# Running the sixteen blocks from loops on TensorE, ScalarE and VectorE instead of written-out code

## The chip, the cores and the metric

The kernel runs on one NeuronCore of a Trainium2 chip. TensorE (PE) multiplies matrices and has a separate queue for loading weights (PEld in the profile); VectorE (DVE), ScalarE (ACT) and GpSimd (POOL) do elementwise work; SyncE (SP) issues the DMA transfers. Each engine has its own list of instructions, and they meet only at semaphores. The metric is the time of one execution on the device in microseconds, the median of several runs.

## The reference

The input is x of shape (2, 2048, 512). After a layer norm without parameters two branches are computed and added to x:

```python
xn = _layernorm(x)
x  = x + attn(xn) + ffn(xn)

# attn, a Mamba2-like scan
z, xc, B, C, dt = split(xn @ in_proj_w)              # 512 -> 1024+1024+64+64+16
v = silu(causal_conv1d(xc, conv_weight, conv_bias))  # 4 taps, 16 heads of 64
k, q = elu(B) + 1, elu(C) + 1
a = exp(-softplus(dt + dt_bias) * exp(A_log))
y = ssd_chunked(q, k, v, a) + D * v                  # a recurrent state per head along the sequence
y = rmsnorm(y) * norm_scale * silu(z)
return y @ out_proj_w                                # 1024 -> 512

# ffn
h = fwht(xn * SU_ug) / 64                            # Walsh-Hadamard transform
up, gate = h @ W_up.T * ..., h @ W_gate.T * ...      # 512 -> 2048 each
h = fwht(silu(gate) * up * SU_dp) / 64
return h @ W_down.T * ...                            # 2048 -> 512
```

## The kernel before

A first stage of some 160 us prepares the weights once: it folds the Hadamard transforms into them, scales them by powers of two and splits each into a high and a low half of 16 bits. Every large product is then three matmuls (high by high, high by low, low by high).

The main part treats 16 blocks of 256 tokens, 8 for each of the 2 sequences (NBLOCKS = 16, NBLK = 8, NT = 2 tiles of 128). The engines don't share a program. Each has a list of steps for one block, written out by hand: PE_STEPS, ACT_STEPS, DVE_STEPS, POOL_STEPS, SP_STEPS. `body(i)` of an engine walks its list for block i, and each step first waits for its semaphores, then issues its work. The steps which matter here:

- On PE: `bc` (L912 by way of `products`, like all large matmuls) projects xn to B, C and dt; `xp`, `z` are the other projections; `F0` to `F15` the up and gate products of a column group; `D0` to `D15` the down products, each waiting for `h_ready`; `int`, `itr`, `st` the products of the scan; `O0`, `O1` the output projection. The block ends D12 O0 D13 D14 st11 D15 O1, and the next begins with bc, xp0, xp1.
- On ACT: `elu` (L1053) computes exponentials of bc's result, `F` (L1063) the SiLU of the gate, `H` (L1069) the high half of h, `de` (L1118) the decays.
- On DVE: `bc` (L1203 to L1210) reads PE's first bank; `cv` (L1232) are the convolution taps; `F` (L1239) multiplies up and gate; `L` (L1243) makes the low half of h and with it raises `h_ready`; `dec` (L1265) and `ml` (L1270) prepare the matrices for itr; `int` (L1279, L1283), `itr` (L1288) and `st` (L1297) read the scan's banks; `ssq` (L1310 and the square root at L221 to L230) belongs to the RMS norm; `xl` writes the low half of the next block's xn. `dec` and `itr` begin with `dve.drain()`, which waits until the engine's earlier instructions have finished.
- On SP: `turn_x` (L265, L266) transposes the next block's xn by DMA; `xT_loaded` counts its transfers, and PE's bc waits for it. `csT` goes to DRAM (cs_rows) and comes back spread over the partitions.

Results of PE go through a ring of four PSUM banks. The semaphores only count up, so that a target depends on the block: a wait for the ring reads

```python
dve.wait_ge(ring_filled, (i + 1) * NR + filled(s))
```

and others have the same form with other counts per block (16 for the column groups, 4, 8, 2). With a Python number i the target is a constant in the instruction. With the counter of a hardware loop it is computed in registers of the engine. SP and POOL work so already: SP's `body(0, 1, first=True)` is written out, then `sp.Fori(0, NBLOCKS - 2)` runs the middle 14 blocks; POOL has all 16 in a `Fori`. PE, ACT and DVE have 16 copies of their body, one behind the other.

At the start of each sequence DVE's `start_sequence()` drains and clears the state and the halo of the convolution. The first DVE block leaves out the step `fin`, which adds up the block before.

Of the kernel before, what the change touches and what calls it, by code (L numbers as in the profile page):

```python
# [24 lines left out]
NBLK = SEQ // TB  # L25
NBLOCKS = BATCH * NBLK
# [114 lines left out]
def program(nc, u, in_w, conv_w, conv_b, a_log, dt_bias, d_param, norm_scale, out_w,  # L141
# [10 lines left out]
    with ctx:  # L152
# [115 lines left out]
        with ExitStack() as prep:  # L268
# [410 lines left out]
            def _(pe):  # L679
# [7 lines left out]
                for step in PREP_PE:  # L687
# [6 lines left out]
                    elif k == "nb":  # L694
                        if n >= 1:
                            pe.wait_ge(norms_taken, n)
                        for m, (src, _) in enumerate(NORM_BLOCKS[n], PIECE[n]):
                            pe.wait_ge(piece_squared, m + 1)
                            w = src.shape[-1]
                            nc.tensor.matmul(banks[6][:, 0:w], ones16[:, :], square[m % 8][:, 0:w],  # L700
                                             start=m == PIECE[n], stop=m == PIECE[n + 1] - 1).then_inc(piece_summed, 1)
# [191 lines left out]
        def _(pe):  # L893
# [113 lines left out]
                                 first=False, last=not down_closes(c)).then_inc(acc_filled, 1)  # L1007

            pe.sem_inc(ring_filled, NR)
            for i in range(NBLOCKS):  # L1010
                body(i)

        @block.scalar
        def _(act):
# [132 lines left out]
                        act.wait_ge(dve_emptied, (i + 1) * NR_DVE + emptied("itr11"))  # L1147
                        high_xn(act, i, at[0])

            for i in range(NBLOCKS):  # L1150
                body(i)

        @block.gpsimd
        def _(pool):
# [33 lines left out]
        def _(dve):  # L1188
# [146 lines left out]
            def final_sum(i):  # L1335
                dve.wait_ge(res_loaded, i * 16)
                dve.wait_ge(h_used, (i + 1) * KF)
                for j in range(NT):
                    dve.wait_ge(acc_filled, (i - 1) * NT + j + 1)
                    nc.vector.scalar_tensor_tensor(res[:, j, :], acc[j][:, :], S_OUT, res[:, j, :], ALU.mult, ALU.add).then_inc(out_ready, 1)  # L1340
                dve.wait_ge(out_ready, i * NT)
                dve.sem_inc(acc_emptied, 1)
# [4 lines left out]
            def start_sequence():  # L1347
                dve.drain()
                nc.vector.memset(state[:, :], 0.0)
                nc.vector.memset(stateK[:, :], 0.0)  # L1350
                nc.vector.memset(halo[:, :, :], 0.0)
                dve.drain()

            nc.vector.memset(q_low[:, :, :], 0.0)
            start_sequence()
            for i in range(NBLOCKS):
                if i == NBLK:
                    start_sequence()
                body(i, first=i == 0)
            final_sum(NBLOCKS)  # L1360


# [22 lines left out]
```

## Time and profile before

| | us |
|---|---|
| median of 3 runs | 1849.29 |
| lowest, highest | 1848.79, 1850.3 |
| the profiled execution | 1849.29 |
| its span (first to last recorded instruction) | 1847.2 |
| granted TensorE clock, mean share of full speed | 0.996 |

| engine | busy us | share of the span | instructions |
|---|---|---|---|
| PE, matmuls | 1794.1 | 97% | 13746 |
| PEld, weight loads | 1241.8 | 67% | 13746 |
| DVE | 1383.8 | 75% | 2859 |
| ACT | 1224.6 | 66% | 2582 |
| POOL | 307.7 | 17% | 270 |

Busy time counts an engine's work, not its register, branch, semaphore and DMA-issuing instructions. Times of a row are microseconds. In a timeline a row is: start, duration, engine, line, operation, output and input by name, shape and type, number of instructions joined, and in brackets the idle time before it with what ended it. In a group of instructions the numbers behind the bar are busy us, mean ns of one, and the idle time before them with its releasers.

### The profile page before, as it was taken

How to read it: one execution, taken by the hardware profiler on the slowest of the kernel's cores; microseconds unless marked ns; L12 is line 12 of the kernel's file. 1: busy time of each engine (PE TensorE's matmuls, PEld its weight loads, DVE VectorE, ACT ScalarE, POOL GpSimd, SP SyncE). 2: the span in 40 equal slices, each digit the busy share in tenths (PEclk: the TensorE clock that was granted, in tenths of full speed). 3: DMA queues.
4: the chain of work that ended last, by engine and by line, in shares of the span. 5: the costliest groups of instructions: out<-in, count | busy, mean ns of one | idle time of the engine just before them, and what ended most of it. 6: DMA issues, size and time to landing. Idle time of an engine off the chain costs nothing.

```text
span 1847.2 us, 37874 instructions
## 1 busy us (share of the span) xinstructions
PE 1794.1 (97%) x13746; PEld 1241.8 (67%) x13746; DVE 1383.8 (75%) x2859; ACT 1224.6 (66%) x2582; POOL 307.7 (17%) x270
## 2 busy tenths in 40 slices
PE   4878999999999999999999999999999999999998
PEld 2336667576766768676766758677666757676675
DVE  6987867869586877858586877958686776958686
ACT  7967848576574848566584847666584857667483
POOL 0000212213030212203021221203021220303021
PEclk9999999999999999999999999999999999999999
DMA  8221223121312223131312322131322213131232
GB/s 326 69 69 49 56 58 81 32 82 38 81 47 62 77 47 76 41 78 41 89 47 58 81 45 76 36 77 47 86 53 58 81 34 75 43 81 47 65 75 58
DMA packets 217573, 125.68 MB, mean 68 GB/s; under 512 B 179662, under 2 KB 180790, under 8 KB 216886
## 3 DMA queue, kind: packets, MB, share of 16 engines
q1 hardware_dynamic: 216870, 122.30, 25.1%
q8 instruction: 109, 1.79, 0.4%
q10 hardware_dynamic: 528, 1.05, 0.2%
q14 instruction: 66, 0.54, 0.1%
HBM read 72.18 MB, written 8.65 MB: 44 GB/s over the span
## 4 chain that ended last, share of the span: by engine, by line
PE 90%; DVE 5%; ACT 1%; DMA 1%; issue 1%; SPq 1%; DVEq 1%; ACTq 0%
PE bank L912 88%; DVE wug L624 1%; DVE wi L666 1%; DMA wi<-n_L_attn_out_proj_w_dram 1%; PE bank L728 1%; PE bank L729 0%; DVE big L509 0%; ACT big L460 0%; DVE wo L675 0%; ACT wi L432 0%; SPq L873 0%; PE bank L717 0%; DVE wd L509 0%; DVE big L510 0%; ACT wi L464 0%
## 5 line engine op out<-in xcount | busy, mean ns | idle before, releaser
L912 PE MATMUL bank<-pair,wug 128*128 128x256 f16 x6144 | 699.8, 273 | 0.0
L912 PEld LDWEIGHTS bank<-pair,wug 128*128 128x128 f16 x6144 | 596.2, 98 | 90.4 <-issue 3.4
L912 PE MATMUL bank<-wd,h 128*128 128x512 f16 x1536 | 360.3, 379 | 0.0
L1185 POOL TENSOR_TENSOR state<-state,dec 128x512 f32<-128x512 f32 x64 | 87.5, 1377 | 1066.3 <-ACT neg L1100 805.7
L912 PEld LDWEIGHTS bank<-wd,h 128*128 128x128 f16 x1536 | 149.2, 98 | 160.4 <-DVE h L1243 0.2
L1232 DVE SCALAR_TENSOR_TENSOR pair<-pair,conv 128x256 f32<-128x256 f32 x384 | 180.2, 514 | 79.0 <-ACT pair L1048 69.1
L912 PE MATMUL bank<-wi,pair 128*128 128x512 f16 (+1 forms) x1152 | 201.6, 330 | 3.1 <-DVEq L1345 3.1
L912 PE MATMUL bank<-pair,wi 128*128 128x256 f16 x1536 | 173.1, 273 | 0.0
L912 PEld LDWEIGHTS bank<-wi,pair 128*128 128x128 f16 x1152 | 101.4, 99 | 98.1 <-issue 3.9
L1114 ACT ACTIVATE Mx<-Mx,cs_own 128x128 f32<-128x128 f32 x512 | 162.2, 388 | 7.6 <-DMA Mx<-cs_rows 7.4
L912 PEld LDWEIGHTS bank<-pair,wi 128*128 128x128 f16 x1536 | 150.0, 98 | 17.0
L1173 POOL TENSOR_TENSOR pair<-v 128x512 f32<-128x512 f16 x64 | 79.5, 1242 | 429.4 <-DMA v<-pair 381.4
L1265 DVE TENSOR_TENSOR Mx<-Mx,Gm 128x512 f32<-128x512 f32 x128 | 99.6, 778 | 32.3 <-ACT Mx L1118 22.5
L1063 ACT ACTIVATE pair<-bank,gate_scale 128x256 f32<-128x256 f32 x128 | 60.4, 472 | 92.1 <-PE bank L912 68.2
L1092 ACT ACTIVATE stateK<-state 128x512 f16<-128x512 f32 x64 | 39.7, 620 | 90.0 <-DVE state L1297 90.0
L1297 DVE SCALAR_TENSOR_TENSOR state<-bank,state 128x512 f32<-128x512 f32 x64 | 44.0, 687 | 72.6 <-PE bank L912 72.2
L1063 ACT ACTIVATE tg<-bank,gate_scale 128x256 f32<-128x256 f32 x128 | 59.9, 468 | 49.7 <-PE bank L912 48.8
L1239 DVE SCALAR_TENSOR_TENSOR tg<-tg,h_scale,bank 128x256 f32<-128x256 f32 x128 | 60.9, 476 | 37.8 <-ACT tg L1063 34.2
L1270 DVE TENSOR_TENSOR Mx<-Mx 128x512 f16<-128x512 f32 x96 | 77.2, 804 | 12.7 <-ACT Mx L1129 10.6
L1118 ACT ACTIVATE Mx<-Mx 128x512 f32<-128x512 f32 x128 | 80.6, 630 | 8.1
L912 PE MATMUL bank<-wo,yT 128*128 128x512 f16 x384 | 85.5, 379 | 0.0
L912 PE MATMUL bank<-wo,Mx 128*128 128x512 f16 x384 | 85.5, 379 | 0.0
(253 smaller groups left out, 2717.0 us busy)
## 6 DMA issues: line engine op xcount, KB each, us to landing
Mx<-cs_rows SPq DMA_DIRECT2D x128, 256.0 KB, 3.6
pair<-in_L_attn_u_dram SPq DMA_DIRECT2D x17, 512.0 KB, 3.6
Mx<-in_L_attn_u_dram SPq DMA_DIRECT2D x16, 512.0 KB, 3.7
out_dram<-Mx SPq DMA_DIRECT2D x16, 512.0 KB, 2.8
big<-in_L_ffn_W_down_dram SPq DMA_DIRECT2D x2, 2048.0 KB, 17.8
wug<-in_L_attn_in_proj_w_dram SPq DMA_DIRECT2D x2, 2048.0 KB, 13.4
pair<-in_L_ffn_W_gate_dram SPq DMA_DIRECT2D x4, 1024.0 KB, 5.3
pair<-in_L_ffn_W_up_dram SPq DMA_DIRECT2D x3, 1024.0 KB, 16.6
```

What stands on the lines that cost most here:

```text
L912: ins = nc.tensor.matmul(out, lhsT, rhs, start=first and n == 0, stop=last and n == len(pairs) - 1)
L1063: nc.scalar.activation(tg[c % 2][:, :], ug[c % 2][:, 0:TB], ACT.Silu, scale=gate_scale[:, c:c + 1]).then_inc(gate_ready, 1)
L1092: nc.scalar.activation(stateK[:, hf * 512:(hf + 1) * 512], state[:, hf * 512:(hf + 1) * 512], ACT.Copy, scale=1.0 / LOW).then_inc(state_hi ...
L1114: nc.scalar.activation(M[q][:, n, :], M[q][:, n, :], ACT.Relu, scale=-1.0, bias=cs_own[:, c, 4 * q + n:4 * q + n + 1])
L1118: nc.scalar.activation(M[q][:, :, :], M[q][:, :, :], ACT.Exp, scale=-1.0).then_inc(M_exp, 1)
L1173: pool.tensor_tensor(by_tile(vd[:, :]), v16[:, 4 * hf:4 * hf + 4, c, 0, :], v16[:, 4 * hf:4 * hf + 4, c, 1, :], ALU.add)
L1185: pool.tensor_tensor(half, half, bcast(dec3[:, 2, c, 8 * hf:8 * hf + 8], HD), ALU.mult).then_inc(state_faded, 1)
L1232: ins = nc.vector.scalar_tensor_tensor(cv[n % 2][:, c, :], x[:, c, j:j + TB], conv[:, CX * j + t:CX * j + t + 1], cv[n % 2][:, c, :], ALU. ...
L1239: nc.vector.scalar_tensor_tensor(tg[c % 2][:, :], tg[c % 2][:, :], h_scale[:, c:c + 1], ug[c % 2][:, TB:2 * TB], ALU.mult, ALU.mult).then_ ...
L1265: nc.vector.tensor_tensor(M[q][:, :, :], M[q][:, :, :], Gm[:, c, :].unsqueeze(1).to_broadcast([P, 4, P]), ALU.mult).then_inc(M_whole, 1)
L1270: nc.vector.tensor_tensor(M_lo[q], M[q][:, :, :], M_hi[q], ALU.subtract).then_inc(M_ready, 1)
L1297: nc.vector.scalar_tensor_tensor(half, o[:, :], 1.0 / PEAK, half, ALU.mult, ALU.add).then_inc(dve_emptied, 1)
```

## The change

PE runs a loop of eight turns with two blocks in each; ACT a loop of sixteen turns with one block; DVE writes out block 0, loops over blocks 1 to 7, starts the second sequence and loops over blocks 8 to 15. The steps, their order and the semaphores are the same.

```diff
@@ -1007,8 +1007,9 @@
             pe.sem_inc(ring_filled, NR)
-            for i in range(NBLOCKS):
-                body(i)
+            with pe.Fori(0, NBLOCKS // 2) as j:
+                body(j * 2)
+                body(j * 2 + 1)
@@ -1147,8 +1148,8 @@
-            for i in range(NBLOCKS):
-                body(i)
+            with act.Fori(0, NBLOCKS) as j:
+                body(j)
@@ -1353,10 +1354,12 @@
             nc.vector.memset(q_low[:, :, :], 0.0)
             start_sequence()
-            for i in range(NBLOCKS):
-                if i == NBLK:
-                    start_sequence()
-                body(i, first=i == 0)
+            body(0, first=True)
+            with dve.Fori(0, NBLK - 1) as j:
+                body(j + 1)
+            start_sequence()
+            with dve.Fori(0, NBLK) as j:
+                body(j + NBLK)
             final_sum(NBLOCKS)
```

In the changed kernel all lines behind PE's loop are one higher. Its program has register operations between the instructions. On DVE, in the stretch of the steps dec12 dec13 F10 F11 int10, stood before (h is the hidden group, pair a name for several buffers, Mx the decay matrices):

```order
L1270 TENSOR_TENSOR Mx<-Mx 128x512 [waits M_high]
L1265 TENSOR_TENSOR Mx<-Mx,Gm 128x512 [waits M_exp] x2
L1239 SCALAR_TENSOR_TENSOR pair<-pair,h_scale,bank 128x256 [waits gate_ready]
L1239 SCALAR_TENSOR_TENSOR tg<-tg,h_scale,bank 128x256 [waits gate_ready]
L1279 TENSOR_TENSOR pair<-bank,dec 128x512 [waits ring_filled,act_emptied]
L1283 SCALAR_TENSOR_TENSOR pair<-pair,scal 128x512 [waits vd_ready]
```

and now stands, in the loop's body:

```order
L1271 TENSOR_TENSOR Mx<-Mx 128x512 [waits M_high]
L1265 REGISTER_ALU
L1266 TENSOR_TENSOR Mx<-Mx,Gm 128x512 [waits M_exp]
L1265 REGISTER_ALU
L1266 TENSOR_TENSOR Mx<-Mx,Gm 128x512 [waits M_exp]
L1239 REGISTER_ALU
L1240 SCALAR_TENSOR_TENSOR pair<-pair,h_scale,bank 128x256 [waits gate_ready]
L1239 REGISTER_ALU
L1240 SCALAR_TENSOR_TENSOR tg<-tg,h_scale,bank 128x256 [waits gate_ready]
L1196 REGISTER_ALU [waits act_emptied]
L1280 TENSOR_TENSOR pair<-bank,dec 128x512 [waits ring_filled]
L1284 SCALAR_TENSOR_TENSOR pair<-pair,scal 128x512 [waits vd_ready]
```

A new wait target mostly has an operation of its own ahead of the instruction (L1271 and L1284 take one that was computed earlier); a drain (not listed) stands ahead of each L1265 operation. On PE the block began before with:

```order
L912 MATMUL bank<-wi,pair 128x144 [waits prepared,dve_emptied,xT_loaded]
L912 MATMUL bank<-wi,pair 128x144 x23
L912 MATMUL bank<-pair,wi 128x256 [waits act_emptied]
L912 MATMUL bank<-pair,wi 128x256 x23
```

and the loop's head is now (ISA is a fused register operation):

```order
L1010 UNCONDITIONAL_BRANCH [waits prepared]
L1010 ISA
L902 ISA [waits xT_loaded]
L912 MATMUL bank<-wi,pair 128x144 [waits dve_emptied]
L912 MATMUL bank<-wi,pair 128x144 x23
L902 ISA
```

The loop's end, behind O1 of the second block of a turn, is:

```order
L912 MATMUL bank<-wo,Mx 128x512 [waits yT_loaded1]
L912 MATMUL bank<-wo,Mx 128x512 x23
L1010 REGISTER_ALU
L1010 COMPARE_AND_BRANCH
```

PE's wait for the transposed xn has moved from the matmul to a register operation ahead of it, and a counter and a branch follow O1.

## Rows read from the trace of the kernel before

**Rows 1.** The page: busy time of the engines; shares of the chain that ended last.
```profile
PE 1794.1 (97%) x13746; PEld 1241.8 (67%) x13746; DVE 1383.8 (75%) x2859; ACT 1224.6 (66%) x2582; POOL 307.7 (17%) x270
...
PE 90%; DVE 5%; ACT 1%; DMA 1%; issue 1%; SPq 1%; DVEq 1%; ACTq 0%
```

**Rows 2.** The chain that ended last: start us, us, what; two blocks.
```profile
488.01 104.46 PE bank L912 x830
...
592.90 104.46 PE bank L912 x830
```

**Rows 3.** Busy us by stretch: stretch, PE, PEld, DVE, ACT, POOL, clock, DMA share, GB/s.
```profile
1527.00:1632.00 105.00, 105.00 (x837) 73.94 (x836) 78.75 (x162) 68.57 (x147) 18.74 (x16) 1.00 0.24 61
```

**Rows 4.** Groups of instructions by line, one group of weight loads, whole run.
```profile
L912 PEld LDWEIGHTS bank<-wi,pair 128*128 128x128 f16 x1152 | 101.4, 99 | 98.1 <-issue 3.9 <-DMA pair<-pair 0.3
```

**Rows 5.** Timeline of the boundary between two blocks, late in the run.
```profile
1626.52 5.06 PEld L912 LDWEIGHTS bank<-wo,Mx 128*128 128x128 f16 x24
...
1627.01 1.28 ACT L1053 ACT_TABLE_LOAD   x1
...
1631.86 1.52 PEld L912 LDWEIGHTS bank<-wi,pair 128*128 128x128 f16 x24 [0.28 <-DMA pair<-pair]
...
1633.61 0.48 DVE L1203 TENSOR_SCALAR raw<-bank,scal 128x256 f32<-128x256 f32 x1 [5.90 <-PE bank L912]
...
1634.95 0.44 ACT L1053 ACTIVATE neg<-neg 128x288 f32<-128x288 f32 x1 [6.65 <-DVE neg L1210]
```

**Rows 6.** Timeline: low half of h and PE's loads for D12, two blocks.
```profile
1194.77 0.43 DVE L1243 TENSOR_TENSOR h<-pair,h 128x256 f16<-128x256 f32 x1
...
1196.03 1.07 PEld L912 LDWEIGHTS bank<-wd,h 128*128 128x128 f16 x6
...
1615.08 0.43 DVE L1243 TENSOR_TENSOR h<-pair,h 128x256 f16<-128x256 f32 x1
...
1615.62 1.07 PEld L912 LDWEIGHTS bank<-wd,h 128*128 128x128 f16 x6
```

**Rows 7.** Timeline: PE's loads for D0, D1, D2 and the low half for D2.
```profile
1661.94 3.66 PEld L912 LDWEIGHTS bank<-wd,h 128*128 128x128 f16 x18
...
1663.66 0.42 DVE L1243 TENSOR_TENSOR h<-pair,h 128x256 f16<-128x256 f32 x1
```

**Rows 8.** SyncE's timeline: transposes of xn, first block, then a looped one.
```profile
261.23 1.26 SPq L266 DMA_TRANSPOSE pair<-pair  x1
262.60 1.20 SPq L265 DMA_TRANSPOSE pair<-pair  x1
...
1625.04 1.27 SPq L266 DMA_TRANSPOSE pair<-pair  x1
1626.49 1.19 SPq L265 DMA_TRANSPOSE pair<-pair  x1
```

**Rows 9.** DVE's timeline in the stretch that ends with D12's low half.
```profile
1167.41 0.69 DVE L1297 SCALAR_TENSOR_TENSOR state<-bank,state 128x512 f32<-128x512 f32 x1 [0.15 <-PE bank L912]
1168.02 0.27 DVE L1310 TENSOR_SCALAR pair<-ssq,scal 128x1 f32<-128x1 f32 x1
1168.36 0.15 DVE L221 TENSOR_SCALAR pair<-pair 128x1 int32<-128x1 int32 x1
1168.59 0.15 DVE L223 TENSOR_SCALAR pair<-pair 128x1 int32<-128x1 int32 x1
...
1188.78 0.75 DVE L1288 SCALAR_TENSOR_TENSOR v<-bank,scal,pair 128x512 f32<-128x512 f32 x1
1189.68 0.48 DVE L1239 SCALAR_TENSOR_TENSOR tg<-tg,h_scale,bank 128x256 f32<-128x256 f32 x1
```

**Rows 10.** Timeline of ACT in the first block.
```profile
166.35 0.44 ACT L1053 ACTIVATE neg<-neg 128x288 f32<-128x288 f32 x1 [6.84 <-DVE neg L1210]
```

**Rows 11.** The page: the DMA queue that brings 16 KB pieces of code.
```profile
q8 instruction: 109, 1.79, 0.4%
```

**Rows 12.** DMA issues: transfers, KB each, us from issue to landing.
```profile
Mx<-cs_rows SPq DMA_DIRECT2D x128, 256.0 KB, 3.6
...
cs_rows<-neg SPq DMA_DIRECT2D x16, 16.0 KB, 1.4
```

## The prediction

> **What bounds the kernel now.** I read the page first. TensorE is busy 97% of the span and carries 90% of the chain that ended last [rows 1]. The chain itself then shows the main part as one block after another: 830 matmuls of L912 from 488.01 and again from 592.90 [rows 2]. Their difference, 104.89 us, is the period of a block, and the piece of each that the chain counts as matmul is 104.46 us. The table of stretches confirms it from another side: in 105 us PE is busy 105.00 [rows 3]. So nothing any other engine does matters unless PE ends up waiting for it, and on PE itself nothing matters unless its queue runs dry.
>
> The weight-load side has room. It is busy 73.94 of those 105 us [rows 3], so it stands still 31 us per block behind the matmuls. The groups of instructions say how rarely PE waited: for the loads of 144- and 512-column products over the whole run 3.9 us of "issue" and 0.3 us for the transposed xn [rows 4]. There is next to nothing to gain.
>
> Last I read the block boundary and the tightest waits of PE. At the boundary PE runs O1, 24 loads in 5.06 us, then bc; DVE has by then stood 5.90 us and ACT 6.65 us, both waiting for the next block's first results [rows 5]. Inside the block the narrowest places are where PE waits for the low half of h that DVE writes at L1243. D12 starts its loads at 1615.62, 0.11 us after the low half ends (1615.08 + 0.43), in one block and at 1196.03, 0.83 us after it (1194.77 + 0.43), in another [rows 6]. D2 is the third group of six in a run of 18 loads, so its first stands 12 x 0.209 behind 1661.94, at 1664.45, and 0.37 us behind the end of h at 1664.08 [rows 7]. The pitch 0.209 is (3.66 - 0.10) / 17.
>
> **What the change adds.** No matmul, vector or activation instruction goes or comes but one table load. With the block number in a register, wait targets that were constants must be computed: about 47 register operations and 7 fused ones per block on PE, 52 and 11 on ACT, 54 and 8 on DVE. Many separate semaphore instructions go in exchange (PE 390 to 230 in the program, ACT 1130 to 857, DVE 263 to 128, over all blocks). And there are back-edges: 7 on PE, 15 on ACT, 6 + 7 on DVE.
>
> *One register operation.* The nearest row is SyncE, which already runs its middle blocks from a loop. Between L266 and the next L265 of turn_x it has 0.11 us in the peeled first block (262.60 - 261.23 - 1.26) and 0.18 us in the loop (1626.49 - 1625.04 - 1.27), so 0.07 us for one operation [rows 8]. On DVE no register operation runs before. What runs are drains and waits: 0.07 us lies between two dependent instructions with a drain (1168.36 - 1168.02 - 0.27), and 0.15 us where also semaphore instructions stand (1189.68 - 1188.78 - 0.75), so 0.08 us for these [rows 9]. SyncE's operation costs about as much as DVE's drain, and I take 0.09 us on DVE. The bounds: nothing (it issues while the instruction ahead runs) and 0.23 us, the pitch of DVE's shortest instruction (1168.59 - 1168.36) [rows 9].
>
> *DVE, exposed operations.* A register operation costs time only where it cannot run under the vector instruction ahead of it: behind a drain or a wait that really blocked. From DVE's last blocking wait for PE (the 0.15 us ahead of L1297 at 1167.41 [rows 9]) to the low half of h for D12 there are five such places: dec12, dec13, itr10, itr11 and F13, which stands behind the wait for y. Five by 0.09 is 0.45 us late. D12's slack runs from 0.11 to 0.83 us [rows 6]; spread evenly over that, 0.45 us late costs (0.45 - 0.11)^2 / (2 x 0.72) = 0.08 us a block, 1.2 us over 15 blocks. For D2 it is cv2, cv3 and L2, three by 0.09 = 0.27 us against 0.37 us [rows 7]: mostly hidden, I put 0.2 us in all. What follows D12 on DVE (xl0, xl1) is as late, and so are SyncE's transposes behind it. PE waited 0.28 us for one of them at this boundary already [rows 5] and, by the group's total of 0.3 us, at hardly any other [rows 4]: one block by about 0.5 us. Sum for DVE 1.9 us. By the lower bound it is 0; by the upper, 5 x 0.23 = 1.15 us late, 15 x (1.15 - 0.47) = 10.2 us at D12, 15 x (0.69 - 0.37) = 4.8 us at D2 and about 1 us at the boundary, 16 us.
>
> The Trainium skill bears on this price: the Vector Engine (DVE) Microarchitecture Reference, section 1.2, says that cheap sequencer instructions such as register arithmetic have a fast path on SyncE's sequencer alone and that on DVE each goes through the full dispatch. By that rule SyncE's 0.07 us is too low for DVE, and the sum would lie in rival C below.
>
> *PE's own operations.* Fully exposed they would be 54 x 0.07 = 3.8 us a block, 60 us in all. I take 0, because they stand one to three together between groups of 6 to 24 matmuls, and the load side idles 31 us a block [rows 3]; even all 3.8 us fit into that eight times.
>
> *ACT.* Between waits it has 68.57 busy us of 105 [rows 3] and stands 6.65 us at the boundary [rows 5]. 63 operations by 0.09 are 5.7 us a block at most, spread out. Value 0; if they delayed exponentials they would show at the same two places of PE, so they are inside DVE's upper bound. The table load that is added once, 1.28 us [rows 5], falls in the first block's wait of 6.84 us [rows 10]: 0.
>
> *Back-edges.* ACT and DVE branch back while they would stand 6.65 and 5.90 us [rows 5]; 0 unless one costs more than that. On PE the body of two blocks is about 3430 instructions, some 214 KB at 64 bytes. Code arrives in pieces: 109 pieces of 1.79 MB, 16 KB each, and a piece takes 0.4% x 16 x 1847 / 109 = 1.1 us on its engine [rows 11]. If the branch makes PE's sequencer wait for a piece, it waits for something like the landing of a small transfer: 1.4 us for 16 KB, 3.6 us for 256 KB [rows 12]. It is covered as far as the sequencer runs ahead of the array over O1's 24 loads, at most 5.06 us [rows 5]. I take 0 as its value; uncovered it is 7 x 1.4 = 10 to 7 x 3.6 = 25 us.
>
> **The sum.** 1.9 us on the profiled execution's own 1849.29 us (span 1847.2 and 2.1 around it), which is also the median of the runs: 1851.2 us, 0.1% more.
>
> **The rivals.**
> A. *The covers hold entirely.* Register operations issue under running instructions everywhere. For: SyncE's 0.07 is near nothing. Against: five stand behind drains. Time 1849.3. It falls in the same class as my forecast; measurements of this kernel cannot tell less than 0.2%, 3.7 us, from no change.
> B. *PE's back-edge starves the queue.* The point from which it decides: the time from branch to first instruction of the head exceeds the lead that PE's sequencer has at the end of O1. For: PE has no idle time to give, and with it 10 to 25 us go to 1859 to 1874. Against: 7 branches only, and 5.06 us of queued loads ahead if the lead is that large. If half is covered, 1853 to 1860. By the Trainium skill (Runtime: NRT & Kernel Launch, section Instruction fetch mechanics) a taken branch to a target outside the two pages then held makes the engine fetch the target's page before it goes on; a body of 214 KB is far outside, and the same section allows PE more room than others.
> C. *Register operations are dear on DVE.* From 0.13 us each: 0.65 late, (0.54)^2 / 1.44 = 0.20 us x 15 at D12 and 0.6 at the boundary, 3.6 us, 1853. At 0.18: 0.90 late, 15 x 0.43 + 15 x 0.17 + 0.9 = 10 us, 1859. At 0.23: 1865. For: DVE's shortest instruction has a pitch of 0.23. Against: its drains take 0.07.
> D. *Faster.* Fewer semaphore instructions let DVE and ACT deliver earlier. But PE's waits that this could remove are 0.28 us at a boundary [rows 5] and parts of an issue sum of 3.9 us [rows 4]: at most 1 us, which is no measurable gain; to be faster by 3.7 us something outside the main part would have to change, and nothing there does.
>
> **Chances.** My forecast with A: 0.51. B: 0.17. C: 0.27. D and anything else that helps: 0.05. So faster by over 0.2% 0.05, within 0.51, slower 0.44. The likeliest case alone spans 1849 to 1853. The range for 8 in 10 runs from 1848.6, just under the fastest run, to 1861.5, which takes in C up to 0.20 us per operation and B up to 1.7 us per back-edge.
>
> **What would show it.** For the sum: the groups give new idle time of PE's loads of wd put down to DVE h L1243, 1 to 2 us in all, and the chain keeps blocks of 105.0 us; gaps on DVE ahead of L1265 and L1288 (one line lower there) grow by some 0.09. For A these idle times stay below 0.5 us. For B: after every second block a gap on PE between O1 and bc, put to issue, and none in the odd ones. For C: the same rows as mine with 0.15 us and more per gap and a period near 105.5 us. Wrong altogether would be a period above 106 us in all blocks with PE's queue as the cause, since I have its own operations at nothing, or a shorter period than 104.89.

## The result and the profile after

The changed kernel takes 1880.82 us (median of 4 runs, 1877.95 to 1884.3), the kernel before 1849.8 us. The ratio is 1.0164, with a 95% interval of 1.0148 to 1.0179: 31 us slower, where 1851.2 was forecast and 1861.5 was the end of the range.

The page of the changed kernel: busy times, shares of the chain that ended last, four groups, the code queue.

```profile
PE 1808.6 (96%) x13745; PEld 1244.5 (66%) x13746; DVE 1387.9 (74%) x2859; ACT 1228.6 (65%) x2583; POOL 308.9 (16%) x270
...
PE 80%; DVE 10%; issue 3%; DVEq 2%; SPq 2%; ACT 1%; DMA 1%; ACTq 0%
...
L912 PEld LDWEIGHTS bank<-wd,h 128*128 128x128 f16 x1536 | 148.0, 98 | 165.4 <-DVE h L1244 5.1
...
L912 PE MATMUL bank<-pair,wi 128*128 128x256 f16 x1536 | 183.8, 282 | 18.9 <-issue 18.9
L912 PEld LDWEIGHTS bank<-pair,wi 128*128 128x128 f16 x1536 | 154.7, 101 | 41.9 <-issue 20.1
...
L1266 DVE TENSOR_TENSOR Mx<-Mx,Gm 128x512 f32<-128x512 f32 x128 | 111.6, 872 | 38.4 <-ACT Mx L1119 24.4
...
q8 instruction: 129, 2.11, 0.5%
```

The same lines of the kernel before:

```profile
L912 PEld LDWEIGHTS bank<-wd,h 128*128 128x128 f16 x1536 | 149.2, 98 | 160.4 <-DVE h L1243 0.2
...
L912 PE MATMUL bank<-pair,wi 128*128 128x256 f16 x1536 | 173.1, 273 | 0.0
...
L1265 DVE TENSOR_TENSOR Mx<-Mx,Gm 128x512 f32<-128x512 f32 x128 | 99.6, 778 | 32.3 <-ACT Mx L1118 22.5
```

The span grew by 36.1 us (1883.3 for 1847.2; this execution is at the long end of its runs). Three new items stand in these groups. The matmuls of xp waited 18.9 us for nothing the trace names ("issue"). The same matmuls took 10.7 us more while they ran (183.8 for 173.1). And the loads of the down product waited 5.1 us for DVE's low half of h, in place of 0.2. Together 34.5; the rest is the start of the main part, 1.6 us later here (163.5 us for 161.9) and between 2 us earlier and 2 us later in the kernels below, e7 apart.

The chain of [rows 2] now shows that the first two items come in one place of every second block:

```profile
806.89 9.56 PE bank L912 x71
816.89 104.59 PE bank L912 x830
...
1018.92 2.70 issue
1021.62 9.58 PE bank L912 x71
1031.64 104.51 PE bank L912 x830
```

The timeline of that boundary, which answers to [rows 5]:

```profile
1011.72 5.06 PEld L912 LDWEIGHTS bank<-wo,Mx 128*128 128x128 f16 x24
...
1016.12 0.41 SPq L857 DMA_DIRECT2D Mx<-in_L_attn_u_dram  x1
1017.14 1.49 PEld L912 LDWEIGHTS bank<-wi,pair 128*128 128x128 f16 x24 [0.35 <-issue]
...
1018.59 0.16 PEld L912 LDWEIGHTS bank<-pair,wi 128*128 128x128 f16 x2
...
1021.62 4.55 PE L912 MATMUL bank<-pair,wi 128*128 128x256 f16 x25 [2.70 <-issue]
1021.63 4.38 PEld L912 LDWEIGHTS bank<-pair,wi 128*128 128x128 f16 x25 [2.88 <-issue]
```

The gap isn't at the loop's head. All 24 matmuls of bc ran, two loads of xp0 were issued, and then PE had nothing for 2.9 us. Busy time by stretch tells what came behind it (columns as in [rows 3]: the clock is the third number from the end):

```profile
1010.00:1017.00 7.00, 7.00 (x34) 3.13 (x32) 3.47 (x6) 1.91 (x2) 0.00 (x0) 1.00 0.41 79
1018.90:1021.60 2.70, 0.02 (x1) 0.00 (x0) 2.38 (x6) 1.35 (x2) 0.00 (x0) 1.00 0.10 33
1021.60:1026.00 4.40, 4.38 (x25) 3.30 (x25) 1.21 (x6) 0.60 (x2) 0.00 (x0) 0.61 0.33 123
1026.00:1031.00 5.00, 5.00 (x48) 4.48 (x47) 2.56 (x6) 2.58 (x7) 0.00 (x0) 1.00 0.00 0
```

After 2.7 us of standing still the granted clock is 0.61 on average for 4.4 us: most of these 25 matmuls ran at the 1.2 GHz level, and they took 4.4 us where 25 of the next stretch take 2.6. So a turn costs 2.9 us of gap and up to 1.8 us of slow matmuls. The clock fell behind six of the seven gaps; behind the first, 2.9 us long too, it stayed.

The operations of the loop's line itself (name, count, duration in ns min/median/max), on PE, ACT and DVE:

```profile
L1010 PEldq COMPARE_BRANCH  x8: 83/3540/3869, 370.1 to 1873.0; - x8
...
L1151 ACTq COMPARE_BRANCH  x16: 40/45/54, 262.9 to 1871.4; - x16
...
L1358 DVEq COMPARE_BRANCH  x7: 50/56/67, 369.2 to 1012.4; - x7
```

A taken branch takes PE 3.5 us, and ACT and DVE, whose bodies are some 280 instructions, 0.05 us. PE's 3.5 us are nearly covered by O1's queued loads (0.35 us are left ahead of bc). A piece is what one transfer of queue q8 brings, 16 KB, and PE's some 27900 instructions (27492 loads and matmuls, 390 others) came in 109 of them before, so a piece is about 256 instructions; the head is the loop's first instruction, to which the branch leads. Theory 1 is that what isn't covered is the second piece of code, which would begin 54 instructions behind the head; the rival is that late work of ACT and DVE makes PE wait.

### The profile page after: what moved, and what is told of

Read it like the earlier page. It is cut to its first block, busy times and chain, and to the rows that moved or that the text cites. A ratio compares the mean times of both kernels' runs of the same rounds, so it can differ in the third digit from the quotient of the medians.

```text
span 1883.3 us, 40159 instructions
## 1 busy us (share of the span) xinstructions
PE 1808.6 (96%) x13745; PEld 1244.5 (66%) x13746; DVE 1387.9 (74%) x2859; ACT 1228.6 (65%) x2583; POOL 308.9 (16%) x270
## 4 chain that ended last, share of the span: by engine, by line
PE 80%; DVE 10%; issue 3%; DVEq 2%; SPq 2%; ACT 1%; DMA 1%; ACTq 0%
PE bank L912 78%; SPq L873 1%; DVE pair L228 1%; DVE pair L230 1%; DVEq L1287 1%; DVE wi L666 1%; DVEq L1312 1%; DVE v L1289 1%; DVE Mx L1271 1%; DVE wug L624 1%; PE bank L728 0%; PE bank L732 0%; DMA wi<-n_L_attn_out_proj_w_dram 0%; PE bank L729 0%; DVE pair L223 0%
## 5 line engine op out<-in xcount | busy, mean ns | idle before, releaser
L1186 POOL TENSOR_TENSOR state<-state,dec 128x512 f32<-128x512 f32 x64 | 80.0, 1260 | 1104.1 <-ACT neg L1101 830.7
L912 PE MATMUL bank<-pair,wi 128*128 128x256 f16 x1536 | 183.8, 282 | 18.9 <-issue 18.9
L912 PEld LDWEIGHTS bank<-pair,wi 128*128 128x128 f16 x1536 | 154.7, 101 | 41.9 <-issue 20.1
L1174 POOL TENSOR_TENSOR pair<-v 128x512 f32<-128x512 f16 x64 | 86.7, 1354 | 426.3 <-DMA v<-pair 377.1
L1266 DVE TENSOR_TENSOR Mx<-Mx,Gm 128x512 f32<-128x512 f32 x128 | 111.6, 872 | 38.4 <-ACT Mx L1119 24.4
L1271 DVE TENSOR_TENSOR Mx<-Mx 128x512 f16<-128x512 f32 x96 | 78.3, 815 | 10.8 <-ACT Mx L1130 9.1
```

The lines of the kernel that those rows point to most:

```text
L912: ins = nc.tensor.matmul(out, lhsT, rhs, start=first and n == 0, stop=last and n == len(pairs) - 1)
L1174: pool.tensor_tensor(by_tile(vd[:, :]), v16[:, 4 * hf:4 * hf + 4, c, 0, :], v16[:, 4 * hf:4 * hf + 4, c, 1, :], ALU.add)
L1186: pool.tensor_tensor(half, half, bcast(dec3[:, 2, c, 8 * hf:8 * hf + 8], HD), ALU.mult).then_inc(state_faded, 1)
L1266: nc.vector.tensor_tensor(M[q][:, :, :], M[q][:, :, :], Gm[:, c, :].unsqueeze(1).to_broadcast([P, 4, P]), ALU.mult).then_inc(M_whole, 1)
L1271: nc.vector.tensor_tensor(M_lo[q], M[q][:, :, :], M_hi[q], ALU.subtract).then_inc(M_ready, 1)
```

## The experiments

### Which engine's loop

```diff
 # e1_act_dve: PE
-            with pe.Fori(0, NBLOCKS // 2) as j:
-                body(j * 2)
-                body(j * 2 + 1)
+            for i in range(NBLOCKS):
+                body(i)
```

> PE stays written out as before; ACT and DVE run their loops. Theory 1 (PE's branch is the loss): in the changed kernel's trace PE loses some 4.4 us in xp0 behind each of 7 back-edges, about 29 us, and only 3.6 us at D12 and some of the 2.6 us at the other block boundaries come from late DVE work. So this kernel should take 1853 to 1856 us, with PE waiting 0.2 to 0.6 us per block for DVE h at D12 and no gap in xp0. Theory 2 (register operations on DVE and ACT delay everything and PE's gap behind bc is a wait for them): 1870 us or more, with the gaps of 2.7 us still there.

Measured: 1856.1 us, ratio 1.0038 (1.0025 to 1.005). Theory 1 stands: no gap; but 6.3 us of waits for h.

```diff
 # e2_pe_only: ACT and DVE as in the kernel before, PE's loop as changed
```

> Only PE runs its loop; ACT and DVE stay written out. Theory 1: the 2.7 us gaps put to issue in xp0 and the slower matmuls behind them are all there, D12 waits for nothing: 7 x 4.2 + 1.6 us at the start of the main part = 31 us, 1878 to 1882 us, since the terms of DVE fall behind a PE that is late anyway or are small. Theory 2: 1850 to 1856 us, no gaps.

Measured: 1864.53 us, ratio 1.0078 (1.0061 to 1.0095). The gaps are there, in xp0 behind the same second load, but only 13.6 us of them, and the clock fell behind just one: +14.5 us, half of what I expected:

```profile
L912 PEld LDWEIGHTS bank<-pair,wi 128*128 128x128 f16 x1536 | 150.5, 98 | 31.4 <-issue 13.6
```

The two parts (+6 and +14.5) don't add up to +31; the runs of the last section say why.

### Where the head lies

```diff
 # e3_pad58 (e7: 420, e8: 88 in place of 116; two of them make one instruction)
             def _(pe):
                 pe.wait_ge(consts_made, 4)
+                for _ in range(116):
+                    pe.wait_ge(consts_made, 4)
```

> The whole change, with 58 more semaphore waits that are already satisfied at the very start of PE's program (116 in the source, two to an instruction). They shift every later PE instruction by 58 places. The gap of 2.7 us comes 54 instructions behind the loop's first one. Theory 1a: that is the end of the 16 KB piece of code in which the head lies; the branch brings the head's piece alone, while O1 covers it, and the next piece is waited for. Shifted by 58 the head lies some 4 instructions into a piece and some 250 follow before the next one, 20 us of work: no gap in xp0, no clock loss, 1853 to 1858 us. Theory 1b: a fixed start-up cost of the branch or of the first computed waits, wherever the head lies: the gap stays at the same 54th instruction, 1878 to 1884 us.

Measured: 1855.0 us, ratio 1.0023 (1.0011 to 1.0034). 58 instructions that do nothing, 160 us ahead of the loop, take away 26 of the 31 us, 2.8 of them in shorter waits for h. The same boundary in e3:

```profile
1007.47 1.49 PEld L914 LDWEIGHTS bank<-wi,pair 128*128 128x128 f16 x24 [0.58 <-issue]
1008.93 5.18 PEld L914 LDWEIGHTS bank<-pair,wi 128*128 128x128 f16 x48
```

xp0 and xp1 run through. The branch still takes 3.9 us (median), so it isn't the branch as such.

> The same with 44: the head lies about 10 places ahead of the end of its piece, so 4 to 5 pairs of bc, 0.3 us of work. Theory 1a: the gap is inside bc and 1.3 us longer than in the changed kernel, 4.2 us on average, and bc and xp0 behind it run at the lower clock for a while: 7 x (4.2 + 1.5) = 40 us on top of e3's 1855, 1890 to 1900 us. Theory 1d: about as the changed kernel, 1880 us.

Measured: 1888.52 us, ratio 1.021 (1.0194 to 1.0225), a little less than expected. The gap moved to where the arithmetic puts it, behind the fourth load of bc:

```profile
1018.91 0.24 PEld L914 LDWEIGHTS bank<-wi,pair 128*128 128x128 f16 x4 [0.90 <-issue]
1023.20 1.93 PEld L914 LDWEIGHTS bank<-wi,pair 128*128 128x128 f16 x17 [4.05 <-issue]
```

> The whole change with 210 more satisfied waits at PE's start: the loop's head then lies about 100 places ahead of the end of its 16 KB piece, in place of 54. Theory 1a (only the head's piece comes with the branch, the next one arrives 4.3 to 4.7 us after bc starts): 24 loads of bc (1.5 us) and some 24 of xp0 (2.6 us) stand in the head's piece, 4.1 us of work; a gap of 0 to 0.6 us behind the 24th load of xp0, too short to change the clock: 1855 to 1859 us. Theory 1d (only a head right at the start of a piece avoids the fetch): the whole gap of about 2.9 us at that new place, 1875 us or more.

Measured: 1878.17 us, ratio 1.0155 (1.0139 to 1.0171). The time misses theory 1a and the trace hits it: the gap is behind the 24th load of xp0, 0.22 us long in this turn, and the group's issue waits over the whole run come to 0.2 us in place of 20.1.

```profile
1025.36 1.49 PEld L914 LDWEIGHTS bank<-wi,pair 128*128 128x128 f16 x24 [0.41 <-issue]
1026.82 2.56 PEld L914 LDWEIGHTS bank<-pair,wi 128*128 128x128 f16 x24
1029.60 2.52 PEld L914 LDWEIGHTS bank<-pair,wi 128*128 128x128 f16 x24 [0.22 <-issue]
```

Most of the missing time is the padding's own. Its waits took until 26.5 us, and the first matmul came at 26.72 us, where it is at 6.84 us before:

```profile
L682 PEldq EVENT_SEMAPHORE  x210: 51/51/51, 3.8 to 26.5; - x105
```

I had not priced 210 waits: (26.5 - 3.8) / 209 = 0.109 us each, 22.7 us. Part of it ran under a wait that was there before, and the main part began at 180.0 us, 18.2 us later than before; from there on e7 took 8.7 us more than the kernel before, where the changed kernel took 34.5 us more. Of these 8.7 us, 6.8 are new waits of the loads for h. 58 of the waits end near 10 us, 3 us beyond the 6.84, which the first stage absorbed (the main part began at 163.5 us, as in the changed kernel).

```diff
 # e4_one_per_turn
-            with pe.Fori(0, NBLOCKS // 2) as j:
-                body(j * 2)
-                body(j * 2 + 1)
+            with pe.Fori(0, NBLOCKS) as j:
+                body(j)
```

> The whole change, but PE's loop has one block in each of 16 turns: 15 back-edges in place of 7, body 1730 instructions or some 111 KB in place of 221 KB. Theory 1a without reuse of fetched code: the same gap at the same place in every block, 1880 + 8 x 4.4 = 1915 us, and as many 16 KB pieces of code on the queue as before. Theory 1c (a body of 111 KB can stay in PE's instruction memory, one of 221 KB cannot; the Trainium skill, Runtime: NRT & Kernel Launch, Instruction fetch mechanics, states 128 KB for PE): no gap in any block, far fewer than 129 pieces fetched, 1853 to 1858 us.

Measured: 1892.1 us, ratio 1.0223 (1.0199 to 1.0246). A body of 111 KB is fetched anew each turn too: 15 gaps, 31.1 us of them, and 145 pieces of code in place of 129. Theory 1c falls; the 1915 us of theory 1a were too much, as these gaps are 2.1 us on average and the clock fell behind six of them. The Trainium skill (Runtime: NRT & Kernel Launch, Instruction fetch mechanics) calls the instruction memory a FIFO and states 128 KiB for PE. This trace agrees that it doesn't serve as a cache: the code of a loop of 111 KB was brought again for every turn.

### DVE's part

In e1 the low half for D12 is late although no single register operation costs more than expected. The trace of DVE and POOL in the kernel before, and then in e1:

```profile
1166.56 0.69 DVE L1265 TENSOR_TENSOR Mx<-Mx,Gm 128x512 f32<-128x512 f32 x1
1166.62 1.54 POOL L1185 TENSOR_TENSOR state<-state,dec 128x512 f32<-128x512 f32 x1 [8.44 <-DVE stateK L1306]
```

```profile
1169.88 1.04 POOL L1185 TENSOR_TENSOR state<-state,dec 128x512 f32<-128x512 f32 x1 [8.46 <-DVE stateK L1306]
1169.90 1.57 DVE L1265 TENSOR_TENSOR Mx<-Mx,Gm 128x512 f32<-128x512 f32 x1 [0.16 <-issue]
```

This is dec11. Before, DVE starts 0.05 us ahead of POOL, takes 0.69 us, and POOL's operation is stretched to 1.54. In e1 the register operation behind the drain (0.16 us of issue in all) puts DVE 0.02 us behind POOL: POOL takes 1.04 and DVE 1.57. It is so in 15 of 16 blocks; the one exception is block 0, which is written out and has no register operation.

```diff
 # e5_early_wait_pad58 (beside the padding of e3; M_turns is a new
 # semaphore that nothing waits for, its increment carries the wait)
-                        dve.drain()
                         dve.wait_ge(M_exp, (i + 1) * 8 + 4 * c + q + 1)
+                        dve.sem_inc(M_turns, 1)
+                        dve.drain()
```

> The kernel of e3_pad58, but DVE's step dec waits for its exponentials (with the register operation for the target) on a semaphore instruction ahead of the drain in place of behind it, so that the operation runs under the instruction before. In e3 and in the changed kernel dec11 starts 0.02 us after POOL's L1185 of the same stretch and takes 1.5 us in 15 blocks of 16; in the kernel before it starts 0.05 us ahead of it and takes 0.69 us, with POOL's at 1.54 us in place of 1.07. Theory P (DVE and POOL share a port, the one that starts first makes the other wait, and the 0.07 us of a register operation behind the drain turns their order round): dec11 is back at 0.69 us, POOL's third L1185 at 1.54, the waits of PE at D12 fall from 1.3 us to below 0.6 in all, and the time from 1855 to 1852 to 1854 us. Theory Q (the sum of register operations on DVE makes the low half late, wherever they stand): dec11 stays long or D12 waits as long as in e3, 1855 us or more, since an instruction was added per dec.

Measured: 1853.4 us, ratio 1.0017 (1.0008 to 1.0026), or 3.0 us over the kernel before where e3 was 5.0 us over it. The groups show what was expected of theory P, in full: no wait for h is left, the 128 dec operations are at 775 ns again, POOL's at 1378 in place of 1260.

```profile
L914 PEld LDWEIGHTS bank<-wd,h 128*128 128x128 f16 x1536 | 149.2, 98 | 160.4
...
L1269 DVE TENSOR_TENSOR Mx<-Mx,Gm 128x512 f32<-128x512 f32 x128 | 99.2, 775 | 37.2 <-ACT Mx L1121 28.4
```

The same on the written-out kernel, by drains alone:

```diff
 # e6_before_drain (e9_before_2drains: two)
+                        if (c, q) == (1, 1):
+                            dve.drain()
                         dve.drain()
```

> The kernel before, everything written out, with one drain more ahead of dec11 alone: 16 instructions of about 0.07 us. Theory P: dec11 starts behind POOL's operation and takes 1.5 us, the low half for D12 is some 0.8 us later, PE waits there 0.2 to 0.6 us in most blocks: 1852.5 to 1855.5 us. Theory Q: 0.07 us a block is hidden by D12's slack of 0.05 to 0.8 us in nearly all blocks: no more than 1851 us.

Measured: 1850.04 us, ratio 0.9999 (0.999 to 1.0008). It didn't test what it should: a second drain costs only 0.05 us, DVE and POOL then started within 0.003 us of each other, and dec11 kept its 0.69 us. So two:

> The kernel before with two more drains ahead of dec11 in place of one. With one, dec11 started together with POOL's L1185 (within 0.003 us) and still took 0.69 us. Two put it some 0.05 us behind. Theory P (who starts first holds the port): dec11 takes 1.5 us in nearly all blocks, POOL's third L1185 about 1.07 us, and PE waits at D12 for 3 to 5 us in all: 1853 to 1855.5 us. Theory Q: 0.1 us per block hidden by the slack, 1850 to 1851 us, dec11 at 0.69 us.

Measured: 1852.48 us, ratio 1.001 (1.0001 to 1.0019). The order turned (POOL first by 0.04 us in 15 of 16 blocks, by 0.52 us in the other), dec11 takes 1.55 us in the 15 and 1.07 us in the other, and PE waits for h, but 1.7 us in all and not 3 to 5, so that the time lies between the ranges of the two theories:

```profile
L912 PEld LDWEIGHTS bank<-wd,h 128*128 128x128 f16 x1536 | 148.7, 98 | 161.9 <-DVE h L1243 1.7
```

Either part alone nearly fits into D12's slack: the register operations without the turned order cost PE nothing there (e5), the turned order without them 1.7 us. Both together cost 5 to 7 us in the changed kernel, e1, e7 and e10, but 2.3 to 2.7 us in e3, e4 and e8, a difference that stays open.

```diff
 # e10_dve_only: DVE's loops, PE and ACT as
+            for i in range(NBLOCKS):
+                body(i)
```

> Only DVE runs its loops. Theory P: dec11 is late by one register operation, so all of e1's loss is here: 1854 to 1857 us, D12 waits of some 5 us. If ACT's register operations had a part in it: below 1853 us.

Measured: 1856.59 us, ratio 1.0032 (1.002 to 1.0044), 5.7 us of waits for h. ACT's loop has no measurable part in e1's loss.

### What makes the gap 2 or 3 us

```diff
 # e11_pe_act: PE's and ACT's loops. DVE as in the kernel before.
 # e12_pe_dve: PE's and DVE's loops. ACT:
-            with act.Fori(0, NBLOCKS) as j:
-                body(j)
+            for i in range(NBLOCKS):
+                body(i)
```

> PE and ACT run loops, DVE is written out. The gap in xp0 was 2.97 us on average with all three loops and 2.0 us with PE's alone, and behind the long ones the clock fell. Theory R (the code of the three engines is fetched at the same moment and PE's second piece waits for ACT's or DVE's): with ACT's back-edges at the same boundary the gaps lie between, 2.3 to 3 us, time 1868 to 1878 us. Theory S (it depends on something else that differs from build to build, such as where the code lies in memory): no order among PE alone, PE with ACT and PE with DVE; a gap of 1.9 or 2.9 us in either.

> PE and DVE run loops, ACT is written out. Theory R: gaps of 2.3 to 3 us, and with the dec11 term 1873 to 1883 us; of the two the one with the engine that branches nearest to PE's second fetch has the longer gaps. Theory S: as said for the run with ACT, gaps of 1.9 or 2.9 us without order.

Measured: 1867.92 us, ratio 1.0102 (1.0086 to 1.0117), with ACT; 1878.1 us, ratio 1.0139 (1.0121 to 1.0157), with DVE. The waits of the xp loads on issue are 13.6 us with PE's loop alone, 11.0 with ACT's, 20.6 with DVE's. ACT's back-edge does nothing, so theory R in its form (code fetched at the same moment) falls; DVE's branch, 0.06 us long and begun over 0.9 us before PE's, is hardly it either. What goes with the gap is the issue of SyncE's 512 KB load of L857: 2.8 to 3.4 us ahead of bc with PE and ACT, 1.0 to 1.1 us with PE and DVE, and within e2 the longest gap, 3.1 us, is the one turn with 1.1. PE went on in xp0 2.8 to 3.7 us after bc had begun in the first case, 4.4 to 4.8 us in the second. SyncE issues the last transpose of xn 4.4 to 4.9 us ahead of bc with ACT and 3.4 to 3.7 with DVE, and the load stands behind it.

The DMA packets of the changed kernel show what lies between. In the turn shown above bc begins at 1017.14. From 1017.1 to 1019.2 the load alone moves 0.49 MB, and the one packet of code follows it:

```profile
q1 hardware_dynamic: 251, 0.49, 76.6%
...
q8 instruction: 1, 0.02, 2.5%
```

(The first line is the window 1017.1 to 1019.2, in which q8 has no packet, the second 1019.2 to 1021.6.) In all seven turns this packet starts 2.0 to 2.3 us after bc and 2.5 to 2.6 us after the branch's end.

```diff
 # e13_res_first, SP_STEPS
-... yd10 yd11 xd res
+... yd10 yd11 res xd
```

> The whole change, with the order of two steps of SyncE turned round: the 512 KB load of the residual (L857) is issued ahead of the four transposes of the next xn in place of behind them. Theory T (the second 16 KB piece of PE's code shares the DMA engines with that load): in the changed kernel the load is issued 1.0 us before bc and the piece arrives 4.3 to 4.7 us after bc starts; with the load some 8 us before bc the piece should arrive 2.5 to 3.3 us after it, gap 1.0 to 1.7 us, no loss of clock: 7 x (4.3 - 1.4) = 20 us less, about 1860 us, unless the transposes now land later and bc waits, up to 1 us a block. Theory R (DVE's loop or its code does it): gap still 2.8 us or more, 1878 us or more.

Measured: 1864.64 us, ratio 1.0077 (1.0062 to 1.0093): 16 us of the 31 are gone by moving one load, against some 20 expected. The gap fell to 0.74 us here (4.9 us over the run), the clock held, and bc waits longer for the transposes, as feared; the last of them lands 0.1 us ahead of bc, the branch has ended 1.1 us ahead:

```profile
1012.12 1.49 PEld L912 LDWEIGHTS bank<-wi,pair 128*128 128x128 f16 x24 [1.47 <-issue]
1013.57 0.16 PEld L912 LDWEIGHTS bank<-pair,wi 128*128 128x128 f16 x2
1014.48 2.60 PEld L912 LDWEIGHTS bank<-pair,wi 128*128 128x128 f16 x24 [0.74 <-issue]
```

Theory T stands: with the load out of the way the packet of code starts 0.8 us after the branch's end, in place of 2.5, and PE goes on in xp0 3.4 us after it, in place of 4.8. The other 0.7 us by which the gap is shorter have only moved ahead of bc. That the packet and the load meet on one DMA engine is inferred from these times; the trace doesn't name the engine. The lengths within a kernel follow the same packet: in e2, with gaps of 1.2 to 3.1 us, it starts within 0.4 us of the end of the load's last packet (0.5 to 1.4 us after bc began, once 2.3), and PE goes on 1.2 to 1.5 us after it has landed.

```diff
 # e14_pe_only_pad58: e2's kernel. e15_loops_all_mended: the whole change,
 # with e5's dec and e13's SP_STEPS. Both:
+                for _ in range(116):
+                    pe.wait_ge(consts_made, 4)
```

> PE's loop alone, its head moved by 58 to the start of a piece. What is left is the branch (3.4 to 4.2 us, of which some 3.4 are covered by loads already queued) in 7 turns: idle time ahead of bc 0.4 to 0.8 us more than before each, 3 to 5 us in all; no gap in xp0: 1852.5 to 1855.5 us.

Measured: 1850.67 us, ratio 1.0004 (0.9995 to 1.0014). PE's loop with its head in the right place costs nothing that can be measured, less than the 3 to 5 us that I expected.

> The whole change with all three mendings: head at the start of a piece, DVE's wait for M_exp ahead of the drain, residual load ahead of the transposes. From e5's 1853.4 us the load's place should change the idle time ahead of bc alone (4.6 us in all there). If the load is what delays the head's piece too, it moves by -2 us; if the transposes and so bc come later, by +2 to +10 us.

Measured: 1851.63 us, ratio 1.001 (1.0001 to 1.0019). That is near the first outcome of the expectation (1.8 us below e5): the idle time of the loads ahead of bc fell from 5.6 to 3.8 us, but the intervals of the two ratios overlap, so that the times alone don't show it. With the gap gone the load's place hardly matters. This is the whole change at +1.7 us in place of +31. No version beats the kernel before, whose PE already stood still nowhere in the main part.

## Why the prediction was wrong

**The back-edges on PE, taken as 0.** This is the step that failed. Rival B had the mechanism (the code behind the branch arrives late), its price for one fetch (1.4 to 3.6 us a turn; measured 3.5 us for the branch, and then 2.9 us of gap) and beside it the rule of the Trainium skill (Runtime: NRT & Kernel Launch, Instruction fetch mechanics) that the target's page is fetched before the engine goes on. The trace agrees so far: the branch lasts 3.4 to 3.9 us. What was wrong is the cover. I asked whether O1's queue outlasts one fetch, and it does: 3.5 us of branch leave 0.35 us ahead of bc. I didn't ask what comes after the head's piece. The fetch brings one piece, the head lay 54 instructions ahead of its end, bc's 24 matmuls take 1.5 us, and PE went on with the next piece 4.5 us after bc had begun: 18.9 us of idle matmuls over the run where I had put 0. Whether 54 or 250 instructions follow decides 26 us, and the place of the head could be counted from the program. I gave B 17% and cut its upper part out of the range.

**The clock.** No term of mine had it. Six of the seven gaps of about 3 us are followed by matmuls at 1.2 GHz, 10.7 us in all. In e2 the clock fell behind one gap of seven, one of 2.2 us and not the longest, so I can't say from which length on it falls.

**One register operation on DVE, 0.09 us.** Right, if a little high: the lag grows by 0.07 to 0.08 us at dec11, dec12, dec13, itr10, itr11 and F13 in e1; SyncE's row had 0.07. Rival C (0.13 and more) falls. By the Trainium skill (Vector Engine (DVE) Microarchitecture Reference, section 1.2) every DVE instruction goes through the full dispatch, register arithmetic too; here that doesn't show as a dearer operation.

**DVE's term, 1.9 us.** Mis-sized by a factor of 2.6: 4.9 us of new waits for h in the changed kernel (5.1 for 0.2), 5.7 us of waits in e10. The count of exposed operations was fair, but a shift of 0.07 us also turned the order of DVE and POOL at dec11, which costs DVE 0.9 us. In the block shown above, e1's DVE is 0.72 us late behind dec11 and still 0.53 us ahead of dec12; the later operations bring it to 0.84 us at the low half for D12, where I had 0.45. The row of dec11 in [rows 9]'s stretch stood 0.05 us ahead of POOL's, less than one register operation; I read DVE's rows without POOL's beside them. D2 waited in one block, 0.23 us, about the 0.2 us forecast.

**PE's own operations, ACT's, the table load: 0.** Right, by e14 (+0.8 us, not measurable, branches included) and e10 against e1.

**Nearly no gain possible.** Right.

## To carry to other kernels

A hardware loop on a saturated engine, with a body much longer than a piece, has two prices at the back-edge: the branch with the piece of its target, and the next piece if the head lies near the end of its own. Put the head at the beginning of a 16 KB piece, or at least some 100 instructions ahead of its end (e7: 4 us of work, gaps of 0.2 us at most). A loop whose body is a piece or so long branches for 0.05 us. And before a few hundredths of a microsecond are called hidden, look at which operation of another engine starts just behind: the order of two starts can be worth more than the shift.

## What the hardware showed

- A taken branch of PE over 111 or 221 KB took 3.3 to 4.4 us, on ACT and DVE over some 18 KB 0.04 to 0.07 us. In e4 a body of 111 KB was fetched again every turn.
- PE went on behind the end of the head's piece 2.1 to 4.8 us after bc had started. The packet with the next piece started 0.7 to 0.8 us after the branch's end where a 512 KB load was issued over 8 us ahead of bc (e13, e15), and 2.5 to 2.6 us after it where the load was issued 1.0 us ahead (changed kernel).
- After idle times of PE's loads of 2.1 to 4.1 us the granted clock fell to the 1.2 GHz level in some turns and stayed in others: it fell behind 2.1 us in e4 and stayed behind 3.1 us in e2.
- An f32 operation of DVE and one of POOL that overlap: the one that starts first keeps its time (0.69 or 1.04 us), the other is stretched (1.54 or 1.57 us). At a difference of 0.003 us DVE still had its 0.69.
- A satisfied wait on PE cost 0.109 us; a second drain on DVE 0.05 us, a register operation there 0.07 us.
